# Attention logits in pairs of blocks, and one-hot matrices built by two engines

### What does this kernel compute?

```python
def _L0_gnn_ref(x, edge_attr, distance, W_f, b_f, W_s, b_s, edge_index, batch):
    z = jnp.concatenate([x[dst], x[src], edge_attr], axis=-1)
    m = jax.nn.sigmoid(z @ W_f + b_f) * jax.nn.softplus(z @ W_s + b_s)
    m = m * jnp.exp(-distance ** 2 / SIGMA ** 2 / 2.0)[:, None]
    out = jax.ops.segment_sum(m, dst, num_segments=x.shape[0])
    return out + x

def gatv2_layer(x, src, dst, Wl, bl, Wr, br, att, bias, n_nodes):   # H = 5 heads, C = 64
    xl = (x @ Wl + bl).reshape(n_nodes, H, C)
    xr = (x @ Wr + br).reshape(n_nodes, H, C)
    e = jax.nn.leaky_relu(xl[src] + xr[dst], NEG_SLOPE)
    alpha = jnp.einsum('ehc,hc->eh', e, att)
    ...
    out = jax.ops.segment_sum(a[:, :, None] * xl[src], dst, num_segments=n_nodes)
```

### What does the change do?

In the logits two blocks form a pair: both are turned together, the pair before is contracted next, then come the whole projections of both and last their half projections. The projections go round four PSUM banks instead of five, there are two banks for the contraction, four buffers for the turned rows, and one store of logits for a pair. In the gated edges ScalarE builds the one-hot matrices of tiles 0 and 1, and VectorE those of tiles 2 and 3 with a comparison, at the end of its block.

```diff
     def hot(self, act, n, k):
 
         need(act, self.summed, BLK * (n - 1))
-        for t in range(BLK):
+        for t in range(self.on_act):
             ins = self.nc.scalar.activation(self.hots[k][:, t, :], self.S["iota_n"][:, :], ACT.Abs, scale=-1.0,
                                             bias=self.S["rel"][:, ds(n * BLK + t, 1)])
         ins.then_inc(self.apart, 1)
         act.wait_ge(self.apart, n + 1)
-        self.nc.scalar.activation(self.hots[k][:, :, :], self.hots[k][:, :, :], ACT.Relu, scale=-1.0, bias=1.0).then_inc(self.hot_ready, 1)
+        ours = self.hots[k][:, 0:self.on_act, :]
+        self.nc.scalar.activation(ours, ours, ACT.Relu, scale=-1.0, bias=1.0).then_inc(self.hot_ready, 1)
+
+    def match(self, dve, n, k):
+
+        need(dve, self.summed, BLK * (n - 1))
+        for t in range(self.on_act, BLK):
+            ins = self.nc.vector.tensor_scalar(self.hots[k][:, t, :], self.S["iota_n"][:, :], self.S["rel"][:, ds(n * BLK + t, 1)], None, ALU.is_equal)
+        ins.then_inc(self.matched, 1)
...
+            if t == self.on_act:
+                need(pe, self.matched, n + 1)
...
+    def turn_two(self, pe, n, u, i, zTp, gathered):
+
+        ident, two = self.S["ident"], ((0, u - 1), (1, u))
+        for x, v in two:
+            pe.wait_ge(gathered[v % RINGS], 16 * BLK * (i + v // RINGS + 1))
+            self.arrived(pe, v, i)
+            for t in range(BLK):
+                self.nc.tensor.matmul(zTp[x][:, t * P:(t + 1) * P], self.z[v % RINGS][:, t, :], ident[:, :], start=(t == 0), stop=False, is_transpose=True, skip_group_check=True)
+        for x, v in two:
+            pe.wait_ge(self.hotT_ready, n + x)
+            for w in range(WIN):
+                for t in range(BLK):
+                    cols = slice(t * P, (t + 1) * P)
+                    mm = self.nc.tensor.matmul(zTp[x][SIDES[1 - t % 2], cols], self.near[v % RINGS][:, t, w, :], self.hotT[v % 2][:, w, cols], start=False,
+                                               stop=(w == WIN - 1), skip_group_check=True)
+            mm.then_inc(self.z_used, 1)
...
-        sums = NodeSums(nc, S, ctx, name, C)
+        sums = NodeSums(nc, S, ctx, name, C, on_act=2)
...
+                    if has(n, 1):
+                        sums.match(dve, n - 1, (u + 1) % 2)
...
-        z, zT, logit = sb("z", [P, BLK, P], RINGS), sb("zT", [P, BLK * P]), sb("logit", [P, BLK * P])
+        z, zT, logit = sb("z", [P, BLK, P], RINGS), sb("zT", [P, BLK * P], RINGS), sb("logit", [P, 2, BLK * P], 1)[0]
         leak = sb("leak", [P, NQ, BLK * P])
         zTp = [ctx.enter_context(nc.psum_tensor(f"zTp_{name}_{k}", [P, BLK * P], F32)) for k in range(2)]
-        tp = [ctx.enter_context(nc.psum_tensor(f"tp_{name}_{q}", [P, BLK * P], F32)) for q in range(NQ)]
-        alp = ctx.enter_context(nc.psum_tensor(f"alp_{name}", [P, BLK * P], F32))
-        gathered, hs_out, al_out = sems("gathered", RINGS), sems("hs_out"), sems("al_out")
+        tp = [ctx.enter_context(nc.psum_tensor(f"tp_{name}_{q}", [P, BLK * P], F32)) for q in range(4)]
+        alps = [ctx.enter_context(nc.psum_tensor(f"alp_{name}_{k}", [P, BLK * P], F32)) for k in range(2)]
+        gathered, hs_out, al_out = sems("gathered", RINGS), sems("hs_out", RINGS), sems("al_out", 1)[0]
...
-                def contract(n, k):
...
-                def turn(n, u, i):
-                    need(pe, zT_ready, n - 1)
-                    near.turn(pe, n, u, i, zTp[u % 2], gathered, BLK)
-                def project_whole(n, k):
+                def whole(n, u, drained):
                     pe.wait_ge(zT_ready, n + 1)
                     for q in range(3):
...
+                        bank = tp[(u % 2 * 3 + q) % 4]
+                        need(pe, leak_ready, drained[q])
                         for side, left in enumerate((wcat, wswap)):
...
+                            mm = nc.tensor.matmul(by_side(bank)[:, side], left[:, q, :], by_side(zT[u % RINGS])[:, side], start=True, stop=True)
                         mm.then_inc(t_ready, 1)
-                def project_halves(n, k):
+                def halves(u, drained):
+                    pe.wait_ge(leak_ready, drained)
                     for q in range(2):
                         for side, left in enumerate((wcat, wswap)):
                             rows = SIDES[1 - side]
...
+                            bank = tp[(u % 2 * 2 + side + 2) % 4]
+                            mm = nc.tensor.matmul(bank[:, q * 2 * P:(q + 1) * 2 * P].rearrange("p (r e) -> p r e", e=P), left[rows, 3 + q, :],
+                                                  by_side(zT[u % RINGS])[rows, side], start=True, stop=True)
                             if q == 1:
                                 mm.then_inc(t_ready, 1)
+                def strip(x):
+                    return slice(x * STRIP, (x + 1) * STRIP)
+
+                def contract(n, u, drained):
+                    x = u % 2
+                    alp = alps[x]
+                    need(pe, logit_ready, n - 1)
+                    for q in range(3):
+                        nc.tensor.matmul(alp[strip(q), :], acat[:, q, :], leak[x][:, q, :], start=True, stop=False, skip_group_check=True)
+                    for side, left in enumerate((acat[:, NQ, :], aswap[:, :])):
+                        nc.tensor.matmul(by_side(alp)[strip(3), side], left, by_side(zT[u % RINGS])[:, side], start=(side == 0), stop=False, skip_group_check=True)
+                    pe.wait_ge(leak_ready, drained)
+                    for y, left, q, cols in ((0, acat[:, 4, :], 4, HALVES[0]), (1, acat[:, 4, :], 4, HALVES[1]),
+                                             (2, acat[:, 3, :], 3, HALVES[0]), (3, alate[:, :], 3, HALVES[1])):
+                        mm = nc.tensor.matmul(alp[strip(y), cols], left, leak[x][:, q, cols], start=False, stop=True, skip_group_check=True)
+                    mm.then_inc(alp_ready, 1)
+
+                def contract_two(n, u, drained):
+                    pe.wait_ge(leak_ready, drained - 8)
+                    contract(n - 1, u - 1, drained - 4)
+                    contract(n, u, drained)
+
                 def body(n, u, i):
-                    turn(n, u, i)
-                    if has(n, 1):
-                        project_whole(n - 1, (u + 1) % 2)
+                    if u % 2 == 0:
+                        return
+                    past = 7 * (n - 1)
+                    need(pe, zT_ready, n - 1)
+                    near.turn_two(pe, n, u, i, zTp, gathered)
                     if has(n, 2):
-                        contract(n - 2, u % 2)
-                    if has(n, 1):
-                        project_halves(n - 1, (u + 1) % 2)
+                        contract_two(n - 2, u - 2, past)
+                    whole(n - 1, u - 1, [past - 2, past, past])
+                    whole(n, u, [past, past + 1, past + 2])
+                    halves(u - 1, past + 4)
+                    halves(u, past + 6)
                 pe.wait_ge(swapped, 64)
                 pe.wait_ge(late_ready, 2)
                 blocks(pe, body)
-                project_whole(NB - 1, 1)
-                contract(NB - 2, 0)
-                project_halves(NB - 1, 1)
-                contract(NB - 1, 1)
+                contract_two(NB - 1, NB - 1, 7 * NB)
...
+                def take_whole(n, x, ready):
...
+                    past = 5 * (n - 1)
+                    take_whole(n - 1, 0, past)
+                    take_whole(n, 1, past + 3)
+                    take_halves(0, past + 6)
+                    take_halves(1, past + 8)
+                    if has(n, 2):
+                        store_logits(n - 3)
...
+                    if u % 2:
                         take_rows(n - 1, u - 1, i)
+                        take_rows(n, u, i)
+                        if has(n, 2):
+                            take_logits(n - 3, u - 3, i)
+                            take_logits(n - 2, u - 2, i)
```

More of the change, by code:

```diff
@@ L917, with __init__ @@
 class NodeSums:
-    def __init__(self, nc, S, ctx, name, width, more=None):
-        self.nc, self.S, self.width, self.more = nc, S, width, more
+    def __init__(self, nc, S, ctx, name, width, more=None, on_act=BLK):
+        self.nc, self.S, self.width, self.more, self.on_act = nc, S, width, more, on_act
         self.sums_to = S["acc_h"] if width == C + H else S["acc3"]
@@ L927, in __init__ @@
         self.apart, self.hot_ready, self.summed, self.added = (ctx.sem(f"{n}_{name}") for n in ("apart", "hot_ready", "summed", "added"))
+        self.matched = ctx.sem(f"matched_{name}") if on_act < BLK else None
     def hot(self, act, n, k):
         need(act, self.summed, BLK * (n - 1))
-        for t in range(BLK):
+        for t in range(self.on_act):
             ins = self.nc.scalar.activation(self.hots[k][:, t, :], self.S["iota_n"][:, :], ACT.Abs, scale=-1.0,
@@ L1413, in body @@
                         finish_message(n - 2, u + UN - 2, i + (u - 2) // RINGS)
+                    if has(n, 1):
```

(81 more changed lines are left out.)

### What does the profiler show before the change?

How to read it: one execution, slowest core, us unless ns; L and a number is a source line. 1 busy time by engine, 2 the same in 40 slices (tenths; PEclk the granted TensorE clock), 3 DMA queues, 4 the chain that set the end, 5 groups by cost and what they waited for, 6 DMA issues and landing times. The chain is left out here.

```text
span 5614.4 us, 125899 instructions
## 1 busy us (share of the span) xinstructions
PE 4104.1 (73%) x31967; PEld 3075.1 (55%) x31967; DVE 3252.7 (58%) x7180; ACT 3067.4 (55%) x7416; POOL 3323.6 (59%) x3341
## 2 busy tenths in 40 slices
PE   1079996499961999974997779999299894055573
PEld 0068886477751666643773256666177552055552
DVE  3934446688876333337878933333688799722266
ACT  0279996566655554433882235555188324755547
POOL 0876662377732655535878965554288687677710
PEclk6589997799985999986999989999699897577785
DMA  9467663776647555541334455555034334622224
GB/s 253 87 151 154 155 153 83 158 130 127 129 102 203 122 120 120 122 93 32 83 77 91 94 130 121 120 120 123 24 81 84 80 92 92 140 53 53 52 57 144
DMA packets 1392328, 618.39 MB, mean 110 GB/s; under 512 B 876801, under 2 KB 1351357, under 8 KB 1390426
## 3 DMA queue, kind: packets, MB, share of 16 engines
q1 hardware_dynamic: 1307692, 534.90, 41.1%
q0 software_dynamic: 63360, 65.01, 7.2%
q10 hardware_dynamic: 21140, 17.02, 1.1%
HBM read 379.93 MB, written 236.09 MB: 110 GB/s over the span
## 5 line engine op out<-in xcount | busy, mean ns | idle before, releaser
L933 ACT ACTIVATE hot_e<-iota_n,rel 128x256 f32<-128x256 f32 x1176 | 501.5, 501 | 420.4 <-PE part_e L946 414.6
L1980 DVE COPY zT_l<-zTp_l 128x512 f32<-128x512 f32 x196 | 135.5, 692 | 899.4 <-PE alp_l L1898 650.7
L1955 ACT ACTIVATE leak_l<-tp_l,bcat 128x512 f32<-128x512 f32 x588 | 372.0, 686 | 439.3 <-PE tp_l L1910 416.6
L963 DVE TENSOR_TENSOR acc<-acc,part_e 128x128 f32 x1176 | 336.6, 286 | 471.8 <-PE part_e L946 345.3
L946 PE MATMUL part_e<-z_e,hot_e 128*128 128x128 f32 x1568 | 280.6, 352 | 387.0 <-DVE acc L1677 187.0
L1049 POOL DMA_INDIRECT z_l<-h_d,src_i x392 | 384.6, 981 | 290.7 <-PE zTp_l L1090 194.5
L1049 POOL DMA_INDIRECT z_l<-g_d,src_i x392 | 384.5, 981 | 288.4 <-PE zTp_l L1090 192.2
L1960 ACT ACTIVATE leak_l<-tp_l,bcat 128x256 f32<-128x256 f32 x784 | 307.8, 476 | 347.1 <-PE tp_l L1917 347.1
L1049 POOL DMA_INDIRECT z_e<-h_d,src_i x392 | 387.3, 988 | 186.0 <-issue 96.1
L946 PEld LDWEIGHTS part_e<-z_e,hot_e 128*128 128x128 f32 x1568 | 258.3, 258 | 409.3 <-DVE acc L1677 187.3
L1185 POOL DMA_INDIRECT z_e<-h_d,row_of_e x392 | 386.1, 985 | 124.4 <-issue 111.3
(11 more groups left out here) (416 smaller groups left out, 11093.2 us busy)
## 6 DMA issues: line engine op xcount, KB each, us to landing
m_d<-m_m SPq DMA_DIRECT2D x196, 138.0 KB
h_d<-h SPq DMA_DIRECT2D x56, 448.0 KB
relb_e<-rel_d SPq DMA_DIRECT2D x196, 128.0 KB
near_e<-h_d SPq DMA_DIRECT2D x392, 64.0 KB
near_e<-g_d SPq DMA_DIRECT2D x392, 64.0 KB
relb_l<-rel_d SPq DMA_DIRECT2D x196, 128.0 KB
near_l<-h_d SPq DMA_DIRECT2D x392, 64.0 KB
z_l<-rest_d SPq DMA_DIRECT2D x196, 128.0 KB
```

The source lines that it names most:

```text
L933: ins = self.nc.scalar.activation(self.hots[k][:, t, :], self.S["iota_n"][:, :], ACT.Abs, scale=-1.0, bias=self.S["rel"][:, ds(n * BLK + t ...
L963: ins = self.nc.vector.tensor_tensor(x, x, part[:, t % 2, :, 0:x.shape[2]], ALU.add)
L1955: nc.scalar.activation(leak[u % 2][:, q, :], tp[q][:, :], ACT.Relu, bias=bcat[:, 0, q:q + 1], scale=1.0 - SLOPE).then_inc(leak_ready, 1)
```

### How fast was the old version?

| what | value |
|---|---|
| median of 3 runs | 5615.21 us |
| profiled execution | 5616.22 us, span 5614.4 us |
| logits, first and second pass (first to last activation) | 1811.0 to 3953.0 us over both; about 1815 to 2485 and 3290 to 3955 us |
| busy in 70 us of the logits (2030 to 2100) | TensorE 70.00, ScalarE 34.49, VectorE 21.39, GpSimd 38.74; DMA 0.51 |
| gated edges (first to last message) | 318.6 to 895.5 us, 98 blocks |
| busy in 70 us of the gated edges (560 to 630) | TensorE 66.29, ScalarE 69.06, VectorE 32.84, GpSimd 46.86; DMA 0.71 |
| granted TensorE clock in both windows | 1.00 |

### What happened to the run time?

New time over old: 0.9809, so faster.

The kernel after takes 5508.63 us (median of 8 runs, 5503.86 to 5513.47) against 5615.79 us before (8 runs): ratio 0.9809, 95% interval 0.9799 to 0.982. It is 107 us faster, where 57 were forecast. The profiled execution's span is 5508.7 us (before: 5614.4). The passes of the logits before ran, by their activations, from 1811 to 2493 us and from 3272 to 3953 us; the bounds in the table of the profile before ("about 1815 to 2485 and 3290 to 3955") were rough.

What follows compares the result with a forecast made beforehand. TensorE's sequence was taken to bound the logits, ScalarE and then a chain through VectorE the gated edges. Shape changes save 53 us, about 43 after filling and draining; gated edges add 14: 5558 us, between 5520 and 5605.

Steps and rivals of the forecast that it cites:

- TensorE's own sequence is the length of the logits stage: Attention logits: TensorE shows no idle time and the other engines are half empty, so its sequence sets the stage's length.
- halving the changes of shape: Logits: passing through the five shapes once for a pair saves about 0.27 us a block, 53 us in 196 blocks.
- The rival, that every group of products costs its gap whatever its neighbours and the pairs add waits: Logits lose 60 us with 0.3 us of waits a block, kernel about 5660 us; chance of slower 0.09.
- a contraction now covers VectorE's copies: Logits: the contraction covers VectorE's two copies; no separate saving was given for it.
- The changes of shape cost about 0.55 us in a block: Logits: each change of the shape used on TensorE's array costs 0.1 to 0.24 us, about 0.55 us a block.
- Filling and draining in pairs costs 5 us for each pass: Logits: working in pairs costs some 5 us for each pass, which leaves about 43 us of the 53.
- ScalarE's freed 1.4 us: Gated edges: ScalarE is full; two Abs and half a Relu less free it by about 1.4 us.
- the comparisons lengthen the chain through VectorE: Gated edges: new comparisons, estimated at 0.5 us, stand in a 5.3 us chain from ScalarE's copy to VectorE's first two additions.
- a block takes 5.8 us and the stage gains 14: Gated edges: a block goes from 5.95 to about 5.8 us, 14 us in all.

### Why was the prediction right in its mechanism and too small in its sum?

The main cause is the price of a change of array shape on TensorE, paid half as often. Forecast were 5558 us, measured 5508.6. Two blocks took 13.79 us of TensorE's sequence and a pair takes 12.95, with the same products and with TensorE never waiting for another engine in the steady part: 0.84 us for five changes fewer, 82 us in the 98 pairs of both passes. That it is the change of shape is shown by putting changes back one place at a time: turning the two blocks of a pair apart adds two changes and 0.30 us to a pair (5534.0 us in all), putting whole projections between the two contractions adds two others and 0.34 us (5554.8 us). Together these four give back 0.64 of the 0.84 us, at 0.15 to 0.17 each; the fifth, at the half projections, was put back by no run, and the starts of their products read 0.19. The Trainium skill, "TensorEngine Tiling (Array Packing)", section Tiling Modes, Key Properties, says that changing the tiling mode, not just the tile, drains TensorE. These traces agree, in that the first weight load behind a change starts only with its product while loads inside a shape start ahead of theirs, and they put 0.15 to 0.17 us on it.

Point by point:

- *TensorE's own sequence is the length of the logits stage; halving the changes of shape shortens it, and no new wait takes it back.* Right. The rival, that every group of products costs its gap whatever its neighbours and the pairs add waits, is out: a group that follows one of the same shape shows no gap, and TensorE has no wait in the steady pairs. That a contraction now covers VectorE's copies is true and worth nothing there: before, TensorE waited for these copies only twice, 13.4 us in all, at the ends of the passes.
- *The changes of shape cost about 0.55 us in a block.* This step failed, in size: they cost 0.84 us. The prediction gives the gaps of two of the five changes, 0.24 and 0.10 us, and not how the rest was added up. What the whole projections, the strips and the half projections lose in a block, by the starts of products before and after, comes to 0.53 us; the transposes and the half-array products lose another 0.30. Those stand in the timeline as one merged row each, with no step in it that could show a gap, so it is likely, but not on record, that they were left out. The saving came out at 0.27 us for a block where it is 0.42: 53 us instead of 82.
- *Filling and draining in pairs costs 5 us for each pass, and the ends bring nothing.* The first half was right: against the kernel with only the row buffers changed a pass is 37 us shorter, where the pairs alone give 41, so about 4 went to the filling and draining. The second half, never said but assumed, was the other failure: a term put at nothing. At the end of each pass the last copy waited for a store that stood behind 20 early loads on one queue; TensorE stood for 6.4 to 7.1 us and then ran six projections at a granted clock of 0.50 to 0.51, the 1.2 GHz level, at 0.86 us each instead of 0.43. With four buffers for the turned rows alone, nothing in pairs, the kernel took 5593.5 us against 5613.2: 20 us, and not one in the steady blocks. The trace of the kernel before has this wait, twice, in the waits of the copy; the prediction took the middle of a pass for the whole.
- *In the gated edges ScalarE's freed 1.4 us cannot be used, because the comparisons lengthen the chain through VectorE; a block takes 5.8 us and the stage gains 14.* Right in the number, 5.82 us and 12.8, and in part by luck. ScalarE's work in a block fell by 1.2 us, from 5.9 to 4.7. The comparisons, estimated at 0.5 us, hold the chain for 0.52, and the chain went from 5.32 to 5.85 us. But TensorE waits at its end only in every second block. From a copy (600.74) through this chain to the sums (606.64) and through TensorE's own work to the next copy but one (612.36) are 11.62 us for two blocks, 5.81 each; the chain's 5.85 equals the block only because TensorE's share of that round, 5.72, is nearly as long. By these rows, as an estimate, without the 0.52 TensorE's own 5.60 us would set the block, so the comparisons cost about 0.2 us of a block. No run moved them, so this is argued and not shown. With the split alone the kernel took 5591.7 us, 21 less with an interval of 14 to 33; the gated edges are 13 of that, the rest lies in stages that it does not touch and is not explained.

The sum as it should have been: 82 for the changes of shape, 20 for the two ends, 8 back for filling and draining, 13 for the gated edges, which is 107 us, as measured. Forecast were 53, nothing, 10 and 14.

### What carries over to other kernels?

Where TensorE shows as fully busy, count the changes of array shape in its stream and give each its price, here 0.15 to 0.17 us, rather than adding up the gaps one happens to see; then order the products so that those of one shape stand together over several blocks. Read the first and the last blocks of a loop as well as the middle: a wait that occurs only twice, with some 12 us each, is easily passed over in a list of waits, and behind it the clock can fall and make it dearer. An engine freed by a split helps only as far as the chain through the other engine, and the work of the engine that waits for both, let it; and where a wait returns in every second block, the round to add up is one of two blocks.

### What was not expected of the hardware?

A stop of TensorE costs more than its length: after 7.1 us of idle time the granted clock was 0.51 for the next six projections, which then took 2.6 us more than at 1.00. And a TensorE that shows 70.00 of 70 us busy at a granted clock of 1.00 still lost some 0.84 us of 6.9 in every block, 12%, to changes of shape that the busy time does not show (five changes, at the price that five fewer gave back).
